# One hundred unread TensorE products in the setup and the first heads of an attention and expert kernel

## The edit

A helper repeats a product of 128 columns of the first weight matrix with 512 columns of it, into a bank that nobody reads before it is written anew. It is called for 16 products ahead of the first q transposes of the setup (after a wait for the bias net's last copy), for 8 ahead of the second scores, and for 4 ahead of each head's transposes of probabilities in turn 0 and in the heads 0 to 2 of turn 1: 16 + 8 + 64 + 12 = 100. Ahead of the first of these in turn 0 TensorE waits for ScalarE's copy that empties `bank_g`; the transposes of turn 0's own head 0 stand ahead of the turn's loop body, and its four products behind them.

```diff
+FILL = 4
@@ turn(b, has), for each head h
                     if moe and 6 < h < 6 + X0:
                         gate_up(h - 6, m)
+                    if b == 0 or (b == 1 and h < 3):
+                        if (b, h) == (0, 0):
+                            pe.wait_ge(set_act, COND_COPIED1)
+                        repeat_product(FILL, bank_g)
                     if att and (b, h) != (0, 0):
                         p_transposes(h, b)
@@ after turn
+            def repeat_product(n, dst):
+
+                for _ in range(n):
+                    nc.tensor.matmul(dst[:], hi("wq", 0, P), hi("wq", 0, 512), start=True, stop=True)
@@ setup
+            pe.wait_ge(rel_ready, 1)
+            repeat_product(4 * FILL, bank_pv)
             q_transposes(0, 0, -1, first)
             k_transposes(-1, first)
             pe.wait_ge(set_dve, NK_COLUMNS)
             scores(0, 0, m_use("KT", -1, first))
             q_transposes(1, 0, -1, first)
+            repeat_product(2 * FILL, bank_pv)
             scores(1, 0, m_use("QP1", -1, first))
```

## What the kernel has to compute

```python
x = x + L0_ffn(L0_cond(x, mask, ...))      # L0_cond: attention; L0_ffn: top 2 of 8 experts + shared
x = x + L1_ffn(L1_cond(x, cond, ...))      # L1_cond: top 2 of 8 experts + shared; L1_ffn: norm

# L0_cond, all in float32
xn = ln(x, g_norm)
q = (xn @ Wq).reshape(b, n, 16, 64);  k, v = split(xn @ Wkv)
q, k = l2norm(q) * q_scale, l2norm(k) * k_scale          # one key and one value more, from cond
sim = q @ k.T * 8 + attn_bias;  sim = where(causal & mask, sim, -big)
out = ln(softmax(sim) @ v @ Wout, g_out)
```

## The kernel as it stood

| what | value |
|---|---|
| time, median of 3 runs | 582.88 us (578.31 to 585.02) |
| the profiled execution: its time, its span | 582.63 us, 580.8 us |
| TensorE busy, of the span | 519.2 us (89%), 4036 products |
| VectorE, ScalarE, GpSimd busy | 426.6 (73%), 320.5 (55%), 258.0 us (44%) |
| TensorE's granted clock, mean of the span | 0.951 |
| granted clock from 30 to 40 us, from 100 to 110, from 110 to 120 | 0.50, 0.71, 0.78 |
| share of the chain of waits: TensorE, VectorE, issue, ScalarE | 67%, 18%, 8%, 6% |

### Its profile

The page is one execution under the profiler, slowest core; times in us unless marked ns, Lnnn a source line. Parts: engine busy times, 40 slices in busy tenths (PEclk is TensorE's granted clock), DMA queues, the critical chain, the costliest instruction groups (busy, mean ns, idle before and its releaser), DMA issues.

```text
span 580.8 us, 12618 instructions
## 1 busy us (share of the span) xinstructions
PE 519.2 (89%) x4036; PEld 432.6 (74%) x4036; DVE 426.6 (73%) x1746; ACT 320.5 (55%) x1011; POOL 258.0 (44%) x348
## 2 busy tenths in 40 slices
PE   2479779899999999999999999999999889988876
PEld 1346556788878877888788887888788677977865
DVE  4978966497569976787679857986689656755864
ACT  2347785456666574667565756666565645531211
POOL 3619678426571827363744576274718200201000
PEclk9859988699999999999999999999999989999997
DMA  7271240010111011102110120102110211020000
GB/s 205 63 266 39 68 116 23 3 36 3 38 38 38 2 46 40 39 2 47 37 38 1 29 57 3 37 2 47 38 38 2 47 38 38 1 47 0 1 11 10
DMA packets 29921, 23.71 MB, mean 41 GB/s; under 512 B 1752, under 2 KB 27928, under 8 KB 29728
## 3 DMA queue, kind: packets, MB, share of 16 engines
q1 hardware_dynamic: 29856, 22.91, 15.5%
HBM read 21.65 MB, written 1.25 MB: 39 GB/s over the span
## 4 chain that ended last, share of the span: by engine, by line
PE 67%; DVE 18%; issue 8%; ACT 6%; DMA 1%; POOL 0%; DVEq 0%; SPq 0%; POOLq 0%; ACTq 0%
PE bank_d L575 10%; PE bank_s L455 8%; PE bank_m L496 5%; PE bank_g L430 5%; PE bank_pv L479 4%; PE bank_g L431 3%; PE bank_g L432 3%; PE bank_u L430 3%; PE bank_u L432 3%; PE bank_u L431 3%; PE bank_d L604 3%; PE bank_m L444 2%; PE bank_pt L465 2%; DVE prob L1126 2%; PE bank_pt L467 2%
## 5 line engine op out<-in xcount | busy, mean ns | idle before, releaser
L844 ACT ACTIVATE prob<-prob,s_min 128x129 f32<-128x129 f32 (+1 forms) x256 | 114.3, 451 | 32.7 <-DVE s_min L1126 32.5
L287 POOL TENSOR_TENSOR bias_b<-bias_all,mask_row 128x257 f32<-128x257 f32 x112 | 79.6, 711 | 22.5 <-DVE mask_row L1171 22.5
L1126 DVE CUSTOM_DVE_ANT_0 prob<-bank_s,bias_b 128x129 f32<-128x129 f32 (+1 forms) x256 | 80.7, 353 | 8.0 <-issue 6.5
L863 ACT ACTIVATE act_g<-bank_g 128x512 f32<-128x512 f32 x72 | 42.5, 590 | 66.4 <-PE bank_g L432 66.4
L575 PE MATMUL bank_d<-down,hid 128*128 128x128 f32 x576 | 77.5, 277 | 1.2 <-DVE acc L1321 1.2
L853 ACT ACTIVATE probT<-bank_pt 128x384 f32<-128x384 f32 x128 | 62.1, 485 | 29.0 <-PE bank_pt L467 28.2
L455 PE MATMUL bank_s<-kT,qT 64*128 64x129 f32 (+1 forms) x512 | 63.2, 367 | 13.1 <-DVE s_min L1126 6.8
L1020 POOL TENSOR_TENSOR oT<-oT,r_rep 128x1024 f32<-128x1024 f32 x16 | 38.1, 2382 | 78.4 <-DMA r_rep<-bias_by_distance 78.4
L575 PEld LDWEIGHTS bank_d<-down,hid 128*128 128x128 f32 x576 | 69.9, 191 | 3.0 <-DVE acc L1321 2.6
L1013 POOL TENSOR_TENSOR qn<-q_raw,rn 128x512 f32<-128x512 f32 x32 | 34.0, 1065 | 83.1 <-DVE rn L1099 83.0
L1298 DVE SCALAR_TENSOR_TENSOR hid<-act_g,bank_g 128x512 f32<-128x512 f32 x72 | 49.0, 681 | 27.9 <-ACT act_g L863 27.1
(11 more groups left out here) (225 smaller groups left out, 1364.0 us busy)
## 6 DMA issues: line engine op xcount, KB each, us to landing
r_rep<-bias_by_distance SPq DMA_DIRECT2D x44, 256.0 KB, 4.1
hid<-in_split SPq DMA_DIRECT2D x9, 295.0 KB, 3.0
bias_all<-bias_by_distance SPq DMA_DIRECT2D x8, 256.0 KB, 5.1
down<-in_down SPq DMA_DIRECT2D x1, 1984.0 KB, 10.2
out<-norm SPq DMA_DIRECT2D x8, 128.0 KB, 3.9
x_sb<-in_x SPq DMA_DIRECT2D x1, 768.0 KB, 9.0
bias_b<-in_split SPq DMA_DIRECT2D x1, 584.0 KB, 6.0
oT<-in_rows SPq DMA_DIRECT2D x1, 384.0 KB, 6.6
```

Of the source, the lines that this page charges most:

```text
L287: engine.tensor_tensor(bias_b[:, h, SB1:SB1 + S + 1], bias_all[:, h, :], mask[:, SB1:SB1 + S + 1], ALU.add)
L844: i = nc.scalar.activation(p[:, at:at + w], p[:, at:at + w], ACT.Exp, scale=-1.0, bias=s_min[:, n % PROBS, t:t + 1], accum_out=s_sum[:, t, ...
L1126: i = V.tensor_tensor_reduce(out=prob[:, n % PROBS, at:at + w], in0=bank_s[h % 2][:, at:at + w], in1=bias_b[:, h, at:at + w], scale=1.0, s ...
```

## A guess before measuring

It took the stretch from 22 to 92 us as paced by VectorE, ScalarE and TensorE in turn. A gain of 5 to 7 us against 4 to 5 us unhidden gave net about -2 us: 580.5 us, range 574 to 589.

## Timing with the edit

The edit cost 0.56% of the run time.

The kernel takes 583.68 us in the median of 20 runs (580.61 to 589.47), against 581.84 us before (20 runs, 575.42 to 585.02). The ratio is 1.0056, 95% interval 1.0031 to 1.0082: slower by 1.8 to 4.8 us. The profiled execution took 584.7 us, its span 582.9 us.

A forecast was written before the change was run, and what follows sets the result against it.

The forecast's parts named there:

- the clock would rise: TensorE, 40 to 90 us: granted clock 0.66 to 0.86 in three of five slices; full clock would shorten work 7.9 us.
- The price of a product: Each added 512-column product on TensorE: 0.24 us at the full clock, 0.43 us at the lower.
- the gain, estimated at 5 to 7 us on the chain: Low-clock stretches on the chain: scores at 38.4 and 74.8 us, q rounds about 89.7 us, VectorE waits; 5 to 7 us.
- 4 to 5 us of unhidden products: First heads, 69 to 77 us and three heads of turn 1: about 16 to 20 products unhidden, costing 4 to 5 us.
- The gain expected from 70 to 92 us: Part of the 5 to 7 us gain: scores at 74.8 us and q rounds about 89.7 us speeding up.
- The overlap: 24 setup products hidden; 76 behind cost 16 to 18 us, against 8.8 us idle plus 7.9 us from the clock.
- The place of the cost: Unhidden products where TensorE already sets the pace: the first heads, 69 to 77 us, the three heads of turn 1.
- The low clock behind 100 us: After 100 us, behind the last product with idle time between: the low clock should stay; no size given.

## Afterwards

### Why the prediction was wrong

It forecast 580.5 us, a gain of about 2 us; the kernel became 0.56% slower (583.68 us for 581.84). The time lies in the range, on the other side of the kernel before.

The main cause: from head 3 of turn 0 on, the products cost more TensorE time on the chain of waits (the work that ended last, followed back step by step) than the higher clock gave back. Up to the scores of heads 6 and 7, made in step 3 of turn 0, the kernel gained 2.95 us (43.74 us for 46.69), and from there to the out projection of turn 1, which closes the attention of sequence 0, it lost 4.27 us (49.73 us for 45.46). In the runs, the last 64 products alone (heads 3 to 15 of turn 0 and heads 0 to 2 of turn 1) made the kernel 1.16% slower than before (ratio 1.0116, interval 1.0073 to 1.0158), and the first 36 alone (setup and heads 0 to 2) changed nothing that shows (0.9993, 0.9954 to 1.0033).

How many products there are matters: with two a head in place of four the clock from 40 to 90 us was 1.00 just the same, that second stretch took 45.60 us, and the kernel was faster than before (ratio 0.9945, interval 0.991 to 0.998); with eight a head it took 63.35 us, and the ratio was 1.0396. The step from four to two is not turn 0 alone: 3.5 us lie ahead of the out projection of turn 1, and 5.3 us between it and the second scores behind the YT transposes (the transposes of the attention's normalised output, with which the experts' work begins), where the clock held with two and fell with four.

Point by point:

- That the clock would rise was right: 1.00 in all windows from 30 to 100 us, 0.66 to 0.86 before in three of the five from 40 to 90.
- The price of a product was right: 0.235 us at the full clock, with 100 of them as forecast all but filling TensorE (47.2 of 50 us busy).
- The step that failed is the gain, estimated at 5 to 7 us on the chain, against 4 to 5 us of unhidden products. What showed was about 3 us (in a second pair of traces of the same code 1.5 us: 44.75 us for 46.25), all of it ahead of 44 us. The first 36 products alone brought it (43.78 us), and half of it was gone at the out projection (90.66 us for 92.15), where TensorE waited for GpSimd's scaling of the attention's output. The gain expected from 70 to 92 us did not come: the 40 products in heads 9 to 15 of turn 0 and in turn 1 lifted the clock there, yet a kernel with them reached the out projection at 91.44 us and one without them at 90.66. These are closer than two traces of the same code (1.0 us apart there), so no gain of those 40 shows.
- The overlap was wrong with it. Of the products 16 to 20 were to stand unhidden, as VectorE and ScalarE were to go on pacing the other heads. After the change the products take 17.6 us of the chain of waits, about 75 of them at 0.235 us (an estimate from these two numbers), and TensorE 48 of the 62 us from 30 to 92 us, for 16 before and 18 with two a head. The chain shows what paces, not what the products cost in the end: with the last 64 left out, the out projection came 2.8 us earlier. That the loss of 4.27 us is close to the 4 to 5 us forecast is in part luck, since with no product in that stretch at all it was still 1.42 us longer than before (46.88 us for 45.46).
- The place of the cost was only partly right. In the first heads the products stand on the chain, as expected (four for 0.94 us at 39.02 us), but there the clock gave back more. The heads 3 to 8, where none was named, cost: without their 24 products the out projection came 2.0 us earlier, with these 24 alone it came 1.9 us later than before (94.09 us for 92.15), and the clock had been 1.00 there before the change.
- The low clock behind 100 us stayed, as forecast, but its worth was not weighed. From the YT transposes of turn 1 to the second scores behind them the kernel before took 15.82 us and the change 15.59. With 8 products in TensorE's wait there, and nothing else, it was 11.60 us, and the kernel took 578.43 us (ratio 0.9952, interval 0.991 to 0.9993). With the change and these 8 it took 579.83 us (ratio 0.9966, interval 0.9937 to 0.9995). One hundred products did not reach the stretch that eight were enough for.
- What was not foreseen: the last split of the weights on VectorE, for which TensorE waits in turn 1, took 1.60 us for 0.75, since GpSimd's square began 0.06 us ahead of it, where before it began 0.28 us behind. With that and a slower step of VectorE ahead of it (the normalised output, 1.31 us for 0.99), 1.2 us went. The Trainium skill, page "SBUF — State Buffer", section "Who interferes with whom", says that a VectorE instruction with two inputs in SBUF contends with a GpSimd instruction that reads SBUF, and that the order of issue decides which of the two is held up. The traces agree: the split ended 1.66 us behind the start of a square of 1.04 us, which leaves 0.62 us for the split behind it; before, the split began first and took 0.75 us, and the square took 1.38 us. In all ten kernels the order decides: where the square began first, by 0.02 to 0.17 us (seven kernels), the split took 1.48 to 1.64 us; where the split began first, by 0.11 to 0.28 us (three), it took 0.75 us.

The traces add up to 1.3 us lost to the out projection and 1.2 us behind it, less 0.2 us in the low stretch; their spans differ by 2.1 us. The runs give 3.3 us (1.8 to 4.8). A second pair of kernels that differ by just these 100 products, both with the 8 products in turn 1, has its out projections 3.3 us apart (94.46 and 91.14), for 1.3 us in the first pair (93.47 and 92.15). In the runs this second pair is only 0.14% apart (ratios 0.9966 and 0.9952), less than either interval: with the clock held in turn 1, a cost of the 100 products is not shown.

What stays open: without the products of heads 3 to 8 the out projection came 2.0 us earlier than with the change and the total did not fall (ratio 1.0059, interval 1.0019 to 1.01); and with these 24 alone the total did not rise (1.0005, interval 0.9966 to 1.0043). So turn 0 alone does not set the total, and a part of the loss may come from behind it. The first of these traces had the slow split, the low clock in turn 1, and two later collisions of VectorE with GpSimd of 1.3 us each. Whether the product count shifts such collisions, or they fall by chance, one trace of each kernel cannot tell. The slow split stood in seven of the eight kernels with products in turn 0, and in neither of the two without. Nor is it shown why two a head kept the clock in turn 1 and four did not.

### What to carry to other kernels

Products that nobody reads are paid for almost in full once the engine has no idle time left: from four to eight a head each added 0.20 us of its 0.235 to the way to the out projection, from two to four 0.09 us. So try the fewest that hold the clock: here two a head held it as well as four and turned a loss of 0.56% into a gain of 0.55%, part of it in a later stretch where the clock held for reasons not shown. Put them where a wait of TensorE is followed by a stretch that TensorE paces at the lower clock, and inside that wait: eight such products shortened that stretch by 4 us and the kernel by 0.48% (interval 0.07 to 0.9%); the hundred others were a loss. Read first, in the chain of waits, which engine paces the stretch: where VectorE and ScalarE paced much of it, from 70 to 92 us, the higher clock brought no gain that shows.

### What the runs showed of the hardware

A VectorE instruction of 16 columns took over eight times its time while GpSimd was at work. In the kernel before, the comparison of the expert choice takes 0.17 us in most turns, and 1.46 us once, inside GpSimd's scaling of oT (the attention's output), and ends when that ends (463.47 and 463.43 us). VectorE's and GpSimd's timelines:

```profile
338.66 0.17 DVE L1272 TENSOR_TENSOR chosen<-cand_left,cand 128x16 f32<-128x16 f32 x1
...
462.01 1.46 DVE L1272 TENSOR_TENSOR chosen<-cand_left,cand 128x16 f32<-128x16 f32 x1
```

```profile
461.07 2.36 POOL L1020 TENSOR_TENSOR oT<-oT,r_rep 128x1024 f32<-128x1024 f32 x1 [10.67 <-DMA r_rep<-bias_by_distance]
```

That turn took 63.15 us between out projections (403.61 to 466.76), the one before it 61.82. GpSimd's scaling starts when a transfer lands, so such collisions come in some turns and not in others, with the same code: between none and two of over 1 us at this instruction in each trace. What makes up the spread of 575 to 588 us between runs of the kernel before is not shown; the clock differs with it, as of 22 runs the fastest (575.85 us) had a mean granted clock of 0.962 and the slowest (588.16 us) 0.937.

TensorE's clock fell in turn 1 behind a wait of 1.25 us in the kernel before and of 2.42 us in the changed one, and held behind a wait of 1.40 us in the kernel with two products a head: the length of the last wait alone does not say whether it falls. Nor does it say for how long: behind the same wait of 2.42 us it was back at 1.00 after some 4 us with the first 36 products alone (from 108 us on), and after some 10 us with all 100 (from about 116 us).
